# The transpositions of the normed rows and the query and key products of a transformer tower, one slot later in a hand-written order of work

## The chip, the cores and the metric

The kernel runs on one core of one Trainium2 chip. Four of the core's engines compute: PE (matrix products), DVE (vector work), ACT (activation functions) and POOL (elementwise work off the main path); SP only issues DMAs. Each engine runs its own list of instructions in order, and a semaphore is the only thing that makes one engine wait for another. The metric is the device time of one execution, in microseconds (us).

## What is computed

A batch of 32 sequences of 128 tokens goes through a four-layer transformer tower (width 256, 16 heads of 16, hidden width 1024), then through one attention layer with rotary embedding, and then through a mixture-of-experts layer with given indices. Cut to what the change touches:

```python
for l in range(L):                                   # L = 4
    h = _layernorm(x, ln1_w[l], ln1_b[l])
    q = (h @ wq[l]).reshape(b, t, H, HD)
    k = (h @ wk[l]).reshape(b, t, H, HD)
    v = (h @ wv[l]).reshape(b, t, H, HD)
    scores = jnp.einsum('bthd,bshd->bhts', q, k) * scale
    scores = jnp.where(causal_mask, scores, -jnp.inf)
    attn = jax.nn.softmax(scores, axis=-1)
    ctx = jnp.einsum('bhts,bshd->bthd', attn, v).reshape(b, t, D)
    x = x + (ctx @ w_proj[l] + b_proj[l])
    h2 = _layernorm(x, ln2_w[l], ln2_b[l])
    x = x + jax.nn.relu(h2 @ w1[l] + b1[l]) @ w2[l] + b2[l]
```

## The kernel before

The 32 sequences are eight groups of four. A group in a layer is an instance, and an instance passes three stages in three steps that follow each other. In step n, stage A works on instance n, stage B on instance n-1 and stage C on instance n-2. There are 32 tower instances (four layers of eight groups), so steps 0 to 31 do stage A for the tower; the eight rotary instances follow with a table of their own, and the experts come last.

- Stage A norms the group's rows on DVE (`stats`, `normalise`, tile a_x), transposes them in two halves on PE (uses "t" 0 and 1, L757, into the one bank ps_a), and forms the query ("q" 0, 1) and key ("k" 0, 1) products of the transposed rows (L765, six matmuls each, again into ps_a). The value products ("v", L746) stand in slots 0 and 1 of the next step. After each use ACT copies the bank to a 16-bit high part and DVE forms the low part from the bank and the high part (L1063 for t, L1066 for q and k); only then may PE overwrite ps_a. SP writes finished queries to DRAM (stack_d) and reads them back in the layout of the scores (qs), and does the same with the keys (ks).
- Stage B is attention, in 16 units of four heads, one unit in each of a step's 16 slots. For a unit, PE forms scores (L703, L706), DVE takes their maxima (L1032), ACT writes them as shifts (L597), PE forms the transposed scores with the shift added (L717, L718), ACT exponentiates (L626), POOL forms the low part (L529), and PE multiplies with the values (L732, L733). Scores run two slots ahead, so that slots 14 and 15 already hold the first two units of instance n, which need the queries and keys that SP has read back.
- Stage C joins the contexts, transposes them ("ct" 0, 1: L776 in slots 2 and 3), projects them ("pj" 0, 1: L787 in slots 4 and 5), adds the result to x on DVE (L1154), norms again (c_x, in slot 6 on DVE), transposes ("t" of stage C, both in slot 7, L792), and runs the feed-forward products (f1, L840, two in each of slots 8 to 11; f2, L849, in slots 12 to 15).

What sets the order is written by hand: for each stage a table lists (kind, half, slot), and each engine's program walks the slots and emits what the tables place there. Within a slot every engine has a fixed order of its own:

- PE: v uses, A uses, transposed scores of slot s (unit s), scores of unit s+2, products with values of unit s-2, C uses.
- ACT: v uses, A uses, shift of unit s+1, exponentials of unit s, C uses.
- DVE: v uses, A uses, maxima of unit s+2, contexts (every second slot), in slots 0 and 1 the norm of stage A, then C uses, then the residual and the statistics of the second norm.

The waits in front of the uses that matter here are these:

```python
wait(pe, a_free, UA + k)                 # PE, each A use: the one before has its low part
pe.wait_ge(a_xn, n * GB + GB)            # PE, t 0: the four normed rows are there
pe.wait_ge(shifted, b * UNITS + u + 1)   # PE, transposed scores: the shift of unit u
pe.wait_ge(c_free, UC + 2)               # PE, pj 0: low parts of both ct
pe.wait_ge(st_k, i * STACK_K + STACK_K)  # PE, first scores of an instance: keys read back
```

Of the kernel before, what the change touches and what calls it, by code (L numbers as in the profile page):

```python
# [69 lines left out]
SCORE = 1.0 / (WS * WS * 16.0)  # L70


A_TOWER = [("t", 0, 3), ("t", 1, 4), ("q", 0, 5), ("q", 1, 6), ("k", 0, 7), ("k", 1, 8), ("v", 0, 0), ("v", 1, 1)]
A_ROTARY = [("t", 0, 2), ("t", 1, 3), ("q", 0, 4), ("qs", 0, 4), ("q", 1, 5), ("qs", 1, 6),
            ("k", 0, 7), ("ks", 0, 8), ("k", 1, 9), ("ks", 1, 10), ("v", 0, 0), ("v", 1, 1)]

# [15 lines left out]
def tower_model_kernel(nc, ids, tok_emb, pos_emb, wq, wk, wv, w_proj, b_proj, ln1_w, ln1_b, ln2_w, ln2_b,  # L92
# [147 lines left out]
    def ua(n, rotary):  # L240
        return n * 12 - 4 * TOWER if rotary else n * 8
# [47 lines left out]
    def uses(table, slot):  # L289
        return [(k, kind, j) for k, (kind, j, at) in enumerate(table) if at == slot]  # L290

    def v_uses(B, slot):

        return [u for u in uses({"t": A_TOWER, "r": A_ROTARY, None: []}[B], slot) if u[1] == "v"]

    def a_uses(A, slot):
        return [u for u in uses({"t": A_TOWER, "r": A_ROTARY, None: []}[A], slot) if u[1] != "v"]

# [386 lines left out]
    def _(pe):  # L685
        mm = nc.tensor.matmul

        def step(n, par, ga, gc, la, lc, A, B, C, prep):
# [32 lines left out]
            def times_v(i, pi, u):  # L721
# [3 lines left out]
                if u in (0, UNITS // 2):  # L725
                    pe.wait_ge(a_free, ua(i, B == "r") + (len(A_ROTARY) if B == "r" else len(A_TOWER)) - int(u == 0))
                if u % 2 == 0:
# [137 lines left out]
        def bias_products_c(n, l):  # L865

            pe.wait_ge(s_ldc, l * LOADS_C + LOADS_C)
            pe.wait_ge(a_free, ua(n, False) + len(A_TOWER) - 2)
            for kt in range(KD):
# [411 lines left out]
```

## Time and profile before

| | |
|---|---|
| median of 3 runs | 2763.73 us (2763.01 to 2768.22) |
| span of the profiled execution | 2762.2 us |
| median less that span | 1.5 us |
| PE busy | 2363.5 us, 86% of the span |
| DVE busy | 1983.9 us, 72% |
| ACT busy | 1664.1 us, 60% |
| POOL busy | 1214.5 us, 44% |

The span runs from the first to the last instruction of the profiled execution. The table gives no time of that execution beyond its span; the runs are timed apart, and their median stands 1.5 us above the span. Busy shares are means over the whole program: in a steady tower step the slots from 8 on differ much from those before, so the rows below are read by stretch.

### The profile page before, as it was taken

The numbers are of one execution on the slowest core, as the hardware profiler recorded it, in microseconds if no ns is written. First come the engines' busy times: TensorE is split into PE (matmuls) and PEld (weight loads), VectorE is DVE, ScalarE is ACT, GpSimd is POOL, SyncE is SP. The second block draws the span as 40 slices with busy tenths as digits, with TensorE's granted clock in tenths as the row PEclk, the third lists the DMA queues.
The fourth block names the chain that finished last, engine by engine and source line by source line (L and its number), as shares of the span: only waits on it lengthen the run. The fifth ranks groups of instructions, "written<-read, shape, count | busy, mean of one in ns | idle before, by whom it ended". The sixth has DMA issues, their size and how long they took to land.

```text
span 2762.2 us, 68104 instructions
## 1 busy us (share of the span) xinstructions
PE 2363.5 (86%) x22960; PEld 1762.1 (64%) x22960; DVE 1983.9 (72%) x3969; ACT 1664.1 (60%) x4088; POOL 1214.5 (44%) x1469
## 2 busy tenths in 40 slices
PE   3698999988899998899999888999886666579999
PEld 1566667766666776666667666666655444456688
DVE  3777776777777777777777777777776667557763
ACT  1566766657676666666666566666555556576610
POOL 4454444435444544544454444444443445752000
PEclk8899999999999999999999999999998888889999
DMA  6332332233233223323332232233123223433300
GB/s 148 76 68 61 73 55 47 47 64 82 50 76 61 50 47 63 82 48 65 65 58 47 62 56 48 61 67 61 36 48 65 55 54 77 73 120 124 107 9 24
DMA packets 171532, 178.04 MB, mean 64 GB/s; under 512 B 37136, under 2 KB 145552, under 8 KB 171152
## 3 DMA queue, kind: packets, MB, share of 16 engines
q1 hardware_dynamic: 167056, 164.77, 28.1%
q0 software_dynamic: 4096, 8.53, 1.1%
q8 instruction: 199, 3.26, 0.5%
q14 instruction: 181, 1.48, 0.2%
HBM read 125.01 MB, written 48.23 MB: 63 GB/s over the span
## 4 chain that ended last, share of the span: by engine, by line
PE 62%; DVE 16%; issue 11%; ACT 5%; DMA 3%; POOL 2%; DVEq 1%; SPq 1%; ACTq 0%; POOLq 0%
PE ps_c L840 14%; PE ps_c L849 12%; PE ps_a L765 4%; PE ps_c L929 4%; DVE a_x L954 3%; PE ps_a L746 3%; PE ps_st L849 3%; PE ps_s L703 3%; PE ps_s L706 3%; PE ps_st L717 3%; PE ps_st L718 3%; DVE negm L1032 3%; PE ps_c L787 2%; PE ps_a L757 2%; DVE c_x L954 1%
## 5 line engine op out<-in xcount | busy, mean ns | idle before, releaser
L529 POOL TENSOR_TENSOR pr_lo<-pr 128x512 f16<-128x512 f32 x640 | 695.0, 1086 | 1124.5 <-ACT pr L626 1051.7
L597 ACT ACTIVATE shift<-mask_ts,negm 128x128 bf16<-128x128 bf16 x2560 | 811.7, 390 | 199.5 <-DVE negm L1032 199.0
L1032 DVE TENSOR_REDUCE negm<-ps_s 128x4 f32<-128x512 f32 x640 | 436.8, 683 | 267.9 <-PE ps_s L706 267.1
L626 ACT ACTIVATE pr<-ps_st 128x512 f32<-128x512 f32 x640 | 371.4, 580 | 107.7 <-PE ps_st L718 107.6
L717 PE MATMUL ps_st<-ident,shift 128*128 128x128 bf16 x2560 | 375.5, 227 | 45.8 <-ACT shift L597 45.7
L840 PE MATMUL ps_c<-c_xt,w1s 128*128 128x512 f16 x1728 | 401.1, 383 | 9.6 <-DVE act L1122 4.8
L718 PE MATMUL ps_st<-qs,ks 128*128 128x128 f16 x2560 | 375.4, 226 | 4.1 <-issue 4.1
L849 PE MATMUL ps_c<-w2s,hid 128*128 128x256 f16 x3072 | 356.1, 272 | 0.2
L717 PEld LDWEIGHTS ps_st<-ident,shift 128*128 128x128 bf16 x2560 | 259.9, 102 | 91.6 <-ACT shift L597 52.5
L703 PE MATMUL ps_s<-mask_ts,ident 128*128 128x512 bf16 x640 | 257.4, 402 | 64.7 <-DMA ks<-stack_d 49.0
L849 PEld LDWEIGHTS ps_c<-w2s,hid 128*128 128x128 f16 x3072 | 290.7, 98 | 33.8
L718 PEld LDWEIGHTS ps_st<-qs,ks 128*128 128x128 f16 x2560 | 261.1, 102 | 46.4 <-issue 6.0
L840 PEld LDWEIGHTS ps_c<-c_xt,w1s 128*128 128x128 f16 x1728 | 159.9, 98 | 188.6 <-issue 9.4
L706 PE MATMUL ps_s<-ks,qs 128*128 128x256 f16 x1280 | 258.4, 285 | 0.0
L1122 DVE TENSOR_SCALAR act<-ps_c,b1c 128x512 f32<-128x512 f32 x256 | 186.3, 745 | 68.4 <-ACT hid L646 68.3
L646 ACT ACTIVATE hid<-ps_c,b1c 128x512 f16<-128x512 f32 x256 | 175.5, 687 | 95.1 <-PE ps_c L840 88.3
L732 PE MATMUL ps_o<-vs,pr 128*128 128x33 f16 x2560 | 215.6, 180 | 19.0 <-DVE o_hl L1040 16.0
L765 PE MATMUL ps_a<-a_xt,wa 128*128 128x512 f16 x768 | 190.9, 385 | 26.5 <-DVE qk_hl L1066 23.6
L732 PEld LDWEIGHTS ps_o<-vs,pr 128*128 128x128 bf16 x2560 | 190.9, 99 | 35.1 <-issue 19.9
L733 PE MATMUL ps_o<-vs,pr_lo 128*128 128x33 f16 x2560 | 212.0, 178 | 0.0
L514 POOL TENSOR_TENSOR x<-x,row 128x256 f32 (+1 forms) x256 | 191.0, 746 | 0.0
L706 PEld LDWEIGHTS ps_s<-ks,qs 128*128 128x128 f16 x1280 | 131.2, 103 | 85.3 <-issue 16.5
(127 smaller groups left out, 3865.1 us busy)
## 6 DMA issues: line engine op xcount, KB each, us to landing
stack_d<-qk_hl SPq DMA_DIRECT2D x80, 512.0 KB, 2.8
qs<-stack_d SPq DMA_DIRECT2D x160, 256.0 KB, 5.0
ks<-stack_d SPq DMA_DIRECT2D x320, 128.0 KB, 5.0
raw_f<-in_L_tok_w_dram SPq DMA_DIRECT2D x8, 1024.0 KB, 6.0
raw_f<-in_L_ffn_W_dram SPq DMA_DIRECT2D x8, 1024.0 KB, 5.3
pr<-in_L_ffn_W_dram SPq DMA_DIRECT2D x7, 1024.0 KB, 6.1
out_dram<-x SPq DMA_DIRECT2D x8, 512.0 KB, 3.1
tokens_d<-c_x SPq DMA_DIRECT2D x4, 512.0 KB, 6.1
```

What stands on the lines that cost most here:

```text
L529: nc.gpsimd.tensor_tensor(pr_lo[:, s % 4].rearrange("p h t -> p (h t)"), flat, hi_view(flat), ALU.subtract).then_inc(p_lo, 1)
L597: last = nc.scalar.activation(shift[:, u % 2, h, :], mask_ts[:, :], ACT.Identity, bias=negm[:, u % 4, h:h + 1])
L626: nc.scalar.activation(pr[:, s % 4], ps_st[s % 2][:], ACT.Exp, scale=SCORE).then_inc(p_exp, 1)
L703: mm(dst[:], ident16[:], mask_ts[:, :].unsqueeze(1).broadcast_to([P, 4, T]), start=True, stop=False)
L706: last = mm(dst[:, 2 * z:2 * z + 2, :], qs[:, pi, p, tok(bb)], ks[:, pi, p, :, tok(bb)], start=False, stop=z == 1)
L717: mm(dst[:, h, :], shift[:, u % 2, h, :], ident16[:], start=True, stop=False)
L718: last = mm(dst[:, h, :], ks[:, pb, p, h % 2, tok(bb)], qs[:, pb, p, tok(bb)], start=False, stop=True)
L732: mm(dst, hi_view(pr[:, u % 4, h, :]), v, start=True, stop=False)
L765: last = mm(ps_a[:, :], w, a_xt[:, kt, hx, :], start=z == 0, stop=z == len(terms) - 1)
L840: last = mm(bank[:, :], w[:, hw, kt, P * j:P * j + P], c_xt[:, kt, hx, :], start=z == 0, stop=z == len(terms) - 1)
L849: last = mm(bank[:, D * i:D * i + D], hid[:, hx, kt, T * bb:T * bb + T], w[:, hw, kt, :], start=z == 0, stop=z == len(terms) - 1)
L1032: V.tensor_reduce(negm[:, u % 4, :], ps_s[u % 2][:], AX_X, ALU.max, negate=True).then_inc(mx, 1)
```

## The change

In the table of stage A for the tower, t, q and k each move one slot later; v stays where it is. The rotary table is not touched.

```diff
-A_TOWER = [("t", 0, 3), ("t", 1, 4), ("q", 0, 5), ("q", 1, 6), ("k", 0, 7), ("k", 1, 8), ("v", 0, 0), ("v", 1, 1)]
+A_TOWER = [("t", 0, 4), ("t", 1, 5), ("q", 0, 6), ("q", 1, 7), ("k", 0, 8), ("k", 1, 9), ("v", 0, 0), ("v", 1, 1)]
```

No instruction is added or taken away. On SP and POOL the order stays the same. ACT's list at the end of slot 2 and in slot 3 of a steady step (cxt is the transposed contexts, L640 their high part; shift the negated maxima, pr the exponentials, a_xt the transposed normed rows):

```order
 L637 ISA
 L640 ACTIVATE cxt<-ps_c 128x512
+L594 REGISTER_ALU
+L597 ACTIVATE shift<-mask_ts,negm 128x128 x4
+L626 ACTIVATE pr<-ps_st 128x512
+L637 REGISTER_ALU
+L640 ACTIVATE cxt<-ps_c 128x512
 L608 ISA
 L610 ACTIVATE a_xt<-ps_a 128x512
```

The high part of t 0 (L610), which came first in slot 3, now stands behind the shift, the exponentials and the second ct of that slot.

DVE's list in slot 5 (c_mv are the statistics of the second norm, taken in slot 4; qk_hl the queries and keys, negm the maxima):

```order
 L948 BN_AGGR c_mv<-c_st 128x2 x2
 L1061 REGISTER_ALU
-L1066 SCALAR_TENSOR_TENSOR qk_hl<-ps_a,bqk,qk_hl 128x512
+L1063 TENSOR_TENSOR a_xt<-ps_a,a_xt 128x512
 L1031 REGISTER_ALU
 L1032 TENSOR_REDUCE negm<-ps_s 128x4
```

Where the low part of q 0 stood now stands the low part of t 1; every later low part of stage A moves up by one place in the same way.

PE's list at the end of slot 8 and the start of slot 9 (L840 are the first feed-forward products, L765 here is the second key product, L717 the transposed scores of slot 9):

```order
 L795 REGISTER_ALU
 L840 MATMUL ps_c<-c_xt,w1s 128x512 x12
+L255 REGISTER_ALU
+L765 MATMUL ps_a<-a_xt,wa 128x512 x6
 L713 REGISTER_ALU
 L717 MATMUL ps_st<-ident,shift 128x128
```

The last key product, which stood in front of slot 8's transposed scores, now stands behind slot 8's feed-forward products.

## Rows read from the trace of the kernel before

**Rows 1.** Head of the page.

```profile
span 2762.2 us, 68104 instructions
```

**Rows 2.** Waits, whole program: who waited for whom, total us, times, longest us.

```profile
PE ps_a L757 <- DVE a_x L954: 69.8, 36, 5.0
```

**Rows 3.** Timeline of PE, step 11: start us, us, what, idle before and its releaser.

```profile
682.95 0.63 PE L776 MATMUL ps_c<-cst,cx 128*128 128x128 f32 x4 [0.98 <-POOL cx L510]
684.79 0.66 PE L757 MATMUL ps_a<-cst,a_x 128*128 128x128 f32 x4 [1.22 <-DVE a_x L954]
685.29 0.22 PE L717 MATMUL ps_st<-ident,shift 128*128 128x128 bf16 x1
...
686.37 0.63 PE L776 MATMUL ps_c<-cst,cx 128*128 128x128 f32 x4
686.86 0.66 PE L757 MATMUL ps_a<-cst,a_x 128*128 128x128 f32 x4
687.35 0.22 PE L717 MATMUL ps_st<-ident,shift 128*128 128x128 bf16 x1
...
689.04 1.47 PE L787 MATMUL ps_c<-wp,cxt 128*128 128x256 f16 x12 [0.45 <-DVE cxt L1117]
...
700.15 1.09 PE L792 MATMUL ps_c<-cst,c_x 128*128 128x128 f32 x8 [0.51 <-DVE c_x L954]
701.08 1.46 PE L765 MATMUL ps_a<-a_xt,wa 128*128 128x512 f16 x6
702.37 0.22 PE L717 MATMUL ps_st<-ident,shift 128*128 128x128 bf16 x1
...
724.98 0.38 PE L703 MATMUL ps_s<-mask_ts,ident 128*128 128x512 bf16 x1
```

**Rows 4.** Timeline of ACT, step 11, slot 3.

```profile
685.98 1.26 ACT L597 ACTIVATE shift<-mask_ts,negm 128x128 bf16<-128x128 bf16 x4
687.15 0.58 ACT L626 ACTIVATE pr<-ps_st 128x512 f32<-128x512 f32 x1
687.62 0.59 ACT L640 ACTIVATE cxt<-ps_c 128x512 f16<-128x512 f32 x1
```

**Rows 5.** Timeline of DVE, step 11, slots 1 to 6.

```profile
681.33 3.41 DVE L954 TENSOR_SCALAR a_x<-x,a_mv,a_rs 128x256 f32 x4
684.66 0.68 DVE L1032 TENSOR_REDUCE negm<-ps_s 128x4 f32<-128x512 f32 x1
...
688.85 0.68 DVE L1063 TENSOR_TENSOR a_xt<-ps_a,a_xt 128x512 f16<-128x512 f32 x1
...
690.79 0.69 DVE L1154 SCALAR_TENSOR_TENSOR x<-ps_c,x 128x512 f32 x1 [0.66 <-PE ps_c L787]
...
692.70 0.75 DVE L1066 SCALAR_TENSOR_TENSOR qk_hl<-ps_a,bqk,qk_hl 128x512 f16<-128x512 f32 x1
...
697.85 2.25 DVE L954 TENSOR_SCALAR c_x<-x,c_mv,c_rs 128x256 f32 x4 [0.21 <-POOL c_rs L504]
```

**Rows 6.** Windows, slots 2 to 7 of steps 2 to 31: us, busy by engine, PEclk.

```profile
680.72:702.37 21.65, 17.96 (x186) 13.27 (x187) 19.87 (x41) 15.51 (x40) 13.18 (x18) 1.00 0.11 38
...
1348.55:1371.12 22.57, 19.43 (x187) 14.44 (x187) 19.96 (x41) 15.71 (x40) 13.34 (x18) 0.92 0.10 36
...
sum 671.18, PE 569.80 PEld 423.52 DVE 601.60 ACT 463.88 POOL 390.09; mean PE 18.99 PEld 14.12 DVE 20.05 ACT 15.46 POOL 13.00
```

**Rows 7.** Window over slots 8 to 13 of step 11, same columns (first PE).

```profile
702.37:724.53 22.16, 22.16 (x212) 15.08 (x210) 17.14 (x31) 17.44 (x43) 10.92 (x14) 1.00 0.61 109
```

**Rows 8.** Timeline of PE, step 22, slot 3.

```profile
1354.91 1.09 PE L776 MATMUL ps_c<-cst,cx 128*128 128x128 f32 x4
```

**Rows 9.** Timeline of SP, step 11: the keys' write and their eight reads.

```profile
704.24 0.38 SPq L390 DMA_DIRECT2D stack_d<-qk_hl  x1
708.60 4.90 SPq L404 DMA_DIRECT2D ks<-stack_d  x8
```

**Rows 10.** The key reads' line, L404: from issue to landing.

```profile
DMA to landing us min/median/max: 2.7/5.0/7.4
```

## The prediction

> **What bounds the kernel now.** I read the page first, then the waits of the whole program, then one steady step on PE, DVE and ACT side by side, and at last windows over the same slots of all steady steps. The span is 2762.2 us [rows 1]. The change concerns steps 0 to 31; of these the 30 steps 2 to 31 have all three stages, and the sum is made over them.
>
> A steady step falls into two parts. From slot 8 on PE has no wait: over slots 8 to 13 of step 11 it is busy 22.16 of 22.16 us, with DVE at 17.14 and ACT at 17.44 [rows 7]. Any product added there lengthens the step by its whole duration. In slots 2 to 7 PE is busy 17.96 of 21.65 us and DVE 19.87, so DVE is the fuller engine [rows 6]. The change takes one product from the part where PE waits and puts it into the part where PE is full.
>
> One of PE's waits in the first part is that of t 0 for the normed rows: 69.8 us in 36 waits over the program [rows 2], 1.22 us in step 11 [rows 3]. The change moves t 0 behind slot 3's other work, so the question is what is late next.
>
> **The change worked through step 11.** From rows 3, start to start: four transpositions take 686.86 to 687.35, 0.49 us. A slot's attention work (transposed scores, scores, products with values) takes 685.29 to 686.37, 1.08 us. A query or key product takes 701.08 to 702.37, 1.29 us [rows 3].
>
> PE now: ct 0 starts at 682.95, as before. The attention work of slot 3 may follow at 683.44, because its shift stood before the norm on DVE; ct 1 follows at 684.52, and t 0 comes at 685.01 [rows 3]. The normed rows end at 681.33 + 3.41 = 684.74 [rows 5], so the wait of 1.22 us is gone and t 0 ends at 685.50. Before, slot 4's attention work began at 687.35 [rows 3].
>
> What is late next is the shift of unit 4. DVE takes that maximum only after the whole norm, from 684.66, and ends it at 685.34 [rows 5]. Before, ACT did the high part of t 0 first and began the shift at 685.98; now that high part stands behind, and the shift can begin at about 685.38, which is 0.60 us earlier [rows 4]. It takes 1.26 us, so PE can go on at about 686.70: a wait of 1.20 us stands where t 0's wait of 1.22 us stood, one slot further on. The removed wait is turned into another wait, not into time.
>
> From there the 0.60 us runs along a chain. The exponentials and the high part of ct 1 follow the shift on ACT at 687.15 and 687.62 [rows 4]; then come DVE's low part of ct 1 and PE's pj 0, which waits for it, at 689.04 [rows 3]. All these move 0.60 us forward, pj 0 to 688.44. The residual of pj 0 moves from 690.79 to 690.19, and behind it, after the statistics, DVE finds the low part of t 1 (0.68 us) where the low part of q 0 (0.75 us) began at 692.70 [rows 5]. That makes 0.60 + 0.07 = 0.67 us. The low part of q 0 then stands where q 1's stood, at no difference, and the second norm moves from 697.85 to 697.18 [rows 5]. PE's transpositions of it, which wait for it, move from 700.15 to 699.48, and the attention work of slot 8 from 702.37 to 701.70 [rows 3].
>
> So at slot 8 the step is 0.67 us early. But before, all of q and k was done by then; now the second key product is still to run, between slots 8 and 9, and costs 1.29 us on a PE that has no wait [rows 3, 7]. Net 1.29 - 0.67 = 0.62 us lost in a step. For 30 steps that is **+18.6 us**. Its bounds: 0 if the chain above gives back all of the product, and 1.29 x 30 = 38.7 us if none of the 0.67 us arrives.
>
> **The clock.** The 30 windows over slots 2 to 7 sum to 671.18 us [rows 6]. Ten of them stand at full clock (2.4 GHz) within 0.1 us of step 11's 21.65 us; the other 20 have a granted clock of 0.85 to 0.93, as step 22's 22.57 us at 0.92 [rows 6]. In step 22 ct 1 in slot 3 takes 1.09 us against 0.63 us in step 11 [rows 3, 8], so it lies in a stretch at 1.2 GHz, and what stands just before that stretch is PE idle twice close together around ct 0, 0.98 and 1.22 us as step 11 shows them [rows 3]. The whole excess is 671.18 - 30 x 21.65 = 21.7 us, part of it the weights' preparation in three steps. In the change ct 0's wait stays, but slot 3's work follows it at once and the second wait comes 2.1 us of work later. Then falls of the clock should get rarer in slots 2 and 3. They may come back in slots 4 to 6, where the waits now lie (1.20 us before slot 4, about 0.6 before pj 0, and a longer wait of q 1 for q 0's low part in slot 6). The bounds are nothing and all of the 21.7 us; I take two thirds, **-14.5 us**, because the pair of waits that precedes the falls is pulled apart in each step.
>
> Rows price one such fall at 22.57 - 21.65 = 0.92 us, since part of the slow stretch lies under waits of PE anyway [rows 6]. The Trainium skill, TensorE: Matmul & The Clock Gate, section Terms, puts the penalty at the throttled time times the share of pulses that is missing. By that rule the same stretch, a granted share of 0.92 over 22.57 us, would be worth 0.08 x 22.57 = 1.8 us, and all 20 falls 36 us. The row decides here; what the rule would make of the sum is the second rival below.
>
> **The keys.** SP's write of the keys is issued at 704.24, 1.87 us after slot 8's start, and its reads from 708.60 to 713.50 [rows 3, 9]. A read lands 5.0 us after its issue in the median and 7.4 at most [rows 10], so the last is there between about 718.1 and 720.9, and the first scores that need it start at 724.98 [rows 3]: 4.1 to 6.9 us to spare. The key product now ends a slot later, which is 22.16 / 6 = 3.7 us, and its low part stands behind slot 8's feed-forward work on DVE, for which I put 0.6 us and at most 1.4 (two operations of the size of 0.68 us [rows 5]). What is left lies between -1.0 and +2.6 us. I take it as hidden, at no cost; if that cover were gone, it would cost up to 1.0 us x 30 = 30 us. The queries are written two slots before the keys and have more to spare. On SP no other DMA stands between these in a steady step, and the load of w2 in a layer's second step waits for slot 12 anyway.
>
> The Trainium skill, DMA: Bandwidth & Descriptors, section Rules for kernel authors, says to issue a DMA early, compute, and wait late. The change does the contrary by one slot; by that rule what it can cost is the third rival, and by the rows above it costs nothing until the margin is used up.
>
> **What else moves.** ACT's high part of k 1 now stands ahead of slot 9's shift, and DVE's low part ahead of slot 9's maximum; the attention behind them has PE's two feed-forward products of slot 9 as cover (ACT 17.44 and DVE 17.14 of 22.16 us [rows 7]); were that gone, it would cost under 0.75 us a step. In step 0 nothing else stands between A's uses, and in step 1 PE also does no stage C; I count nothing for either, and at most one slot, 3.7 us, for step 1.
>
> **Sum.** 18.6 - 14.5 = +4.1 us on the span of 2762.2: 2766.3. The median of the runs is 1.5 us above that span, so **2767.8 us**. Its own range, with all or none of the clock's excess returned, is 2761 to 2782. A difference under 0.2%, 5.5 us, is about what a measurement of this kernel cannot tell from no change.
>
> **The rivals.**
> - *The removed wait is gained.* If the shift of unit 4 were ready by the end of t 0 (685.50), nothing would take the wait's place, and 1.22 x 30 = 36.6 us would go: 2727 us. For it speaks that the wait is real in 36 steps [rows 2]; against it, that the maximum for that shift begins only when the norm ends [rows 5]. It decides if the shift ends before 685.50. Chance 0.11.
> - *The clock stays up and is worth its full price.* The same +18.6 us, but all 20 falls go and each was worth 1.8 us, half of a slow stretch: 18.6 - 36 = -17, 2746 us. It gains as soon as more than 10 such falls go. The rows price a fall at half of that [rows 6]. This is the page's rule on the penalty. Chance 0.06.
> - *The keys come late.* The first scores in slot 14 wait about 1.0 us for DMA in each step, on top of the forecast: up to 2798 us, about 2783 if every second step waits. For it: the margin is nearly used up [rows 3, 9, 10]. Against it: the bound takes the longest landing every time. Chance 0.11.
> - *Nothing changes.* PE has the same work in a step and its waits only change places; the 0.67 us and the clock together give back the 1.29 us: 2763.7 us. Chance 0.12.
>
> **Numbers.** The forecast has 0.60. Of it 0.31 lies above 2769.2, 0.27 within 0.2% of 2763.7, and 0.02 below. Slower: 0.31 + 0.11 = 0.42. Same: 0.27 + 0.12 = 0.39. Faster: 0.11 + 0.06 + 0.02 = 0.19. The range 2755 to 2786 leaves out the first rival, most of the second and the worse half of the third, together about 0.2.
>
> **What would show it.** In the trace after: t 0 without a wait for a_x; a wait of about 1.2 us of PE for the shift in front of slot 4; the second norm about 0.67 us earlier against the step's start; slots 8 and 9 together 1.29 us longer, with PE full; fewer windows of slots 2 to 7 below full clock; no wait for ks in front of slot 14. The prediction is wrong if the shift's wait does not appear, if the clock falls as often as before, or if PE waits for ks.

## The result and the profile after

The changed kernel takes 2759.16 us, the median of 12 runs (2754.86 to 2762.95), against 2763.41 us for the kernel before in 12 runs on the same chip. The ratio is 0.9979 with an interval of 0.9971 to 0.9988: by the ratio 5.8 us faster (3.3 to 8.0; the two medians are 4.2 us apart), a gain at the edge of what this kernel's measurement tells. 2767.8 us was predicted, a loss of 4.1 us. The profiled execution's span is 2758.6 us, 3.6 below [rows 1].

The waits of the whole program, which answer to [rows 2], and the timelines of step 11 show that nearly every mechanism came as forecast. The waits (total us, times, longest us):

```profile
PE ps_st L717 <- ACT shift L597: 76.4, 89, 4.0
...
PE ps_s L703 <- DMA ks<-stack_d: 49.8, 5, 19.3
...
PE ps_a L757 <- DVE a_x L954: 33.6, 8, 4.9
```

t 0's wait for the normed rows fell from 69.8 us in 36 waits to 33.6 in 8, all of them in the steps that do stage A for the rotary instances. What came instead is the first row, the shift. PE in step 11 (start us, us, what, idle before and its releaser):

```profile
681.12 0.64 PE L776 MATMUL ps_c<-cst,cx 128*128 128x128 f32 x4
681.59 0.60 PE L757 MATMUL ps_a<-cst,a_x 128*128 128x128 f32 x4
683.33 0.23 PE L717 MATMUL ps_st<-ident,shift 128*128 128x128 bf16 x1 [1.13 <-ACT shift L597]
...
685.05 1.47 PE L787 MATMUL ps_c<-wp,cxt 128*128 128x256 f16 x12 [0.48 <-DVE cxt L1117]
...
692.89 1.47 PE L765 MATMUL ps_a<-a_xt,wa 128*128 128x512 f16 x6 [1.05 <-DVE qk_hl L1066]
695.79 1.09 PE L792 MATMUL ps_c<-cst,c_x 128*128 128x128 f32 x8 [0.35 <-DVE c_x L954]
...
701.69 1.46 PE L765 MATMUL ps_a<-a_xt,wa 128*128 128x512 f16 x6
```

t 0 runs straight behind ct 1, and 1.13 us of waiting stand in front of slot 4, where 1.20 was forecast. q 1's longer wait for q 0's low part came too, 1.05 us (L765 at 692.89). The last row is the second key product, now behind a feed-forward product of slot 8. DVE in the same step:

```profile
677.95 3.41 DVE L954 TENSOR_SCALAR a_x<-x,a_mv,a_rs 128x256 f32 x4
681.28 0.68 DVE L1032 TENSOR_REDUCE negm<-ps_s 128x4 f32<-128x512 f32 x1
...
686.80 0.69 DVE L1154 SCALAR_TENSOR_TENSOR x<-ps_c,x 128x512 f32 x1 [0.65 <-PE ps_c L787]
...
688.56 0.69 DVE L1063 TENSOR_TENSOR a_xt<-ps_a,a_xt 128x512 f16<-128x512 f32 x1
...
693.65 2.09 DVE L954 TENSOR_SCALAR c_x<-x,c_mv,c_rs 128x256 f32 x4 [0.21 <-POOL c_rs L504]
```

The maximum of unit 4 (681.28) still stands behind the whole norm; the shift hangs on it. The windows answer to [rows 6] and [rows 7]: slots 2 to 7 of steps 11, 13 and 22, the sum of all 30 such stretches, then slots 8 to 13 of step 11 (us; busy us of PE, PEld, DVE, ACT, POOL; granted clock):

```profile
677.34:698.02 20.68, 16.68 (x181) 12.60 (x182) 18.90 (x40) 14.91 (x39) 13.06 (x18) 1.00 0.03 9
...
798.04:818.72 20.68, 18.08 (x180) 13.92 (x181) 18.90 (x40) 14.91 (x39) 13.05 (x18) 0.92 0.02 9
...
1345.39:1367.45 22.06, 18.34 (x180) 13.75 (x181) 18.98 (x40) 14.91 (x39) 13.27 (x18) 0.92 0.03 9
...
sum 630.34, PE 510.28 PEld 383.98 DVE 573.70 ACT 443.18 POOL 387.56; mean PE 17.01 PEld 12.80 DVE 19.12 ACT 14.77 POOL 12.92
...
698.02:721.46 23.44, 23.44 (x218) 15.65 (x217) 17.91 (x32) 18.12 (x44) 10.91 (x14) 1.00 0.69 130
```

The first part of a step, slots 2 to 7, fell from 21.65 to 20.68 us; slots 8 to 13 rose from 22.16 to 23.44, with PE busy in every microsecond of it. Of the 30 first parts 6 stand below full clock; 20 did before. A fall has no fixed price: step 22 takes 1.2 us more than the even steps at full clock beside it (20.88 us), but step 13, with the same granted clock of 0.92, takes no longer than step 11.

Where the 3.6 us lie is seen when step 1 and the 30 steady steps are cut out whole, before and after (us first, granted clock third from the end):

```profile
67.08:127.03 59.95, 41.70 (x382) 32.40 (x380) 42.93 (x67) 33.10 (x89) 25.23 (x25) 0.81 0.33 71
127.03:1945.11 1818.08, 1648.74 (x16501) 1231.85 (x16500) 1378.80 (x2695) 1195.38 (x3004) 865.48 (x1080) 0.97 0.30 60
```

```profile
68.46:122.16 53.70, 39.88 (x381) 30.58 (x380) 41.70 (x67) 32.26 (x88) 24.69 (x24) 0.83 0.35 79
122.16:1942.60 1820.44, 1636.01 (x16503) 1213.17 (x16500) 1368.48 (x2695) 1195.84 (x3004) 862.54 (x1082) 0.98 0.29 60
```

The 30 steps, on which the whole prediction was spent, changed by +2.36 us. Step 1, which it counted as nothing, changed by -6.25 us.

### The profile page after: what moved, and what is told of

Read it like the earlier page. It is cut to its first block, busy times and chain, and to the rows that moved or that the text cites. A ratio compares the mean times of both kernels' runs of the same rounds, so it can differ in the third digit from the quotient of the medians.

```text
span 2758.6 us, 68104 instructions
## 1 busy us (share of the span) xinstructions
PE 2344.5 (85%) x22960; PEld 1737.2 (63%) x22960; DVE 1973.7 (72%) x3969; ACT 1663.3 (60%) x4088; POOL 1211.8 (44%) x1469
## 4 chain that ended last, share of the span: by engine, by line
PE 57%; DVE 19%; issue 13%; ACT 4%; POOL 3%; DMA 3%; DVEq 1%; SPq 1%; ACTq 0%; POOLq 0%
PE ps_c L840 14%; PE ps_c L849 12%; PE ps_c L929 4%; PE ps_a L765 4%; DVE negm L1032 3%; PE ps_a L746 3%; PE ps_st L849 3%; DVE a_x L954 3%; PE ps_s L703 2%; PE ps_s L706 2%; PE ps_st L718 2%; PE ps_st L717 2%; PE ps_c L787 2%; DVE x L1154 2%; ACT shift L597 1%
## 5 line engine op out<-in xcount | busy, mean ns | idle before, releaser
L717 PE MATMUL ps_st<-ident,shift 128*128 128x128 bf16 x2560 | 370.3, 225 | 76.4 <-ACT shift L597 76.4
L840 PE MATMUL ps_c<-c_xt,w1s 128*128 128x512 f16 x1728 | 403.1, 385 | 9.5 <-DVE act L1122 4.8
L717 PEld LDWEIGHTS ps_st<-ident,shift 128*128 128x128 bf16 x2560 | 256.4, 101 | 124.6 <-ACT shift L597 89.3
L703 PE MATMUL ps_s<-mask_ts,ident 128*128 128x512 bf16 x640 | 254.8, 398 | 66.1 <-DMA ks<-stack_d 49.8
L840 PEld LDWEIGHTS ps_c<-c_xt,w1s 128*128 128x128 f16 x1728 | 160.6, 98 | 190.9 <-issue 13.6
L765 PE MATMUL ps_a<-a_xt,wa 128*128 128x512 f16 x768 | 191.2, 386 | 42.2 <-DVE qk_hl L1066 39.7
L732 PEld LDWEIGHTS ps_o<-vs,pr 128*128 128x128 bf16 x2560 | 189.7, 98 | 39.8 <-issue 14.7
L1154 DVE SCALAR_TENSOR_TENSOR x<-ps_c,x 128x512 f32 (+1 forms) x144 | 99.1, 688 | 120.5 <-PE ps_c L849 94.8
```

The source lines that it names most:

```text
L703: mm(dst[:], ident16[:], mask_ts[:, :].unsqueeze(1).broadcast_to([P, 4, T]), start=True, stop=False)
L717: mm(dst[:, h, :], shift[:, u % 2, h, :], ident16[:], start=True, stop=False)
L732: mm(dst, hi_view(pr[:, u % 4, h, :]), v, start=True, stop=False)
L765: last = mm(ps_a[:, :], w, a_xt[:, kt, hx, :], start=z == 0, stop=z == len(terms) - 1)
L840: last = mm(bank[:, :], w[:, hw, kt, P * j:P * j + P], c_xt[:, kt, hx, :], start=z == 0, stop=z == len(terms) - 1)
```

## The experiments

The theory after this comparison has three parts. (a) The gain lies in step 1, where the clock falls less under the bias products. (b) In the steady steps the order costs 11 to 13 us and the clock gives back as much. (c) What bounds the first part of a steady step is the chain norm, maximum of unit 4, shift, on DVE. The rivals: the gain lies in the steady steps; a fall of the clock is worth twice as much, or nothing; PE's products bind. All times below are medians, with ratio and interval against the kernel before in the same session.

### The order changed in step 1 alone, and everywhere but there

```
# in part; A_LATE is the new table. The second kernel has the two tables swapped
+def a_uses(A, slot, n):
+    late = isinstance(n, int) and n == 1
```

> The table of the change is used in step 1 alone; every other step keeps the order of before. Theory: nearly all of the change's gain lies in step 1, whose time fell by 6.25 us between the two traces, so this kernel gains about 5 to 6 us, ratio near 0.998. Rival: the 6 us of step 1 are chance of one profile and the gain comes from the steady steps; then this kernel is within 1 us of before.

> The table of the change is used in every step but step 1, which keeps the order of before. Theory: the 30 steady steps lose about 0.4 us each, 12 us, to the key product in PE's full part and get 12 to 14 us back because the clock seldom falls in slots 2 to 7; so this kernel is 1 to 2 us above before or equal to it. Rival: the steady steps gain by themselves, and this kernel is about 4 us faster than before, like the whole change.

Step 1 alone: 2761.65 us, ratio 0.9987 (0.9975 to 0.9999), 3.6 us faster (0.3 to 6.9). All but step 1: 2763.64 us, ratio 0.9993 (0.9984 to 1.0003), between 4.4 faster and 0.8 slower. The two gains, 3.6 and 1.9, sum to 5.5; the whole change's is 5.8. Step 1 of the first, and the 30 steady steps of the second:

```profile
66.66:119.45 52.79, 38.75 (x383) 28.85 (x381) 40.74 (x67) 33.27 (x89) 26.04 (x25) 0.85 0.37 81
```

```profile
126.02:1941.99 1815.97, 1632.46 (x16502) 1212.27 (x16500) 1367.99 (x2695) 1194.91 (x3004) 862.30 (x1080) 0.98 0.30 60
```

Step 1 is 7.2 us shorter in its profile, as in the change, and the steady steps are 2.1 us shorter where the change's own were 2.4 longer. Single profiles differ in the rest: the steady steps of the first kernel, which have the order of before, came out 3.7 us shorter than before's, and all that follows them, also unchanged, 5.3 us longer. Step 1 does not vary so: it took 59.95, 59.91, 59.77 and 59.65 us in four kernels that keep its order of before, and 53.70 and 52.79 with the new one. So the gain in step 1 is real. In the steady steps there is none that the times tell from zero, though they allow up to 4.4 us, as the rival had it; the forecast of +4.1 lies outside the interval.

### PE kept busy in its two waits, with the order of before

```
# in part: the fills and the waits behind them
+def fill(count):
+    for z in range(count):
+        mm(ps_a[:, 0:P], ident16[:], ident16[:], start=True, stop=True)
 # c_use, ct 0, the 24 steps that prepare no weights
+    pe.wait_ge(a_free, UA)
+    fill(12)
     pe.wait_ge(o_ctx, c * 8 + 8)
 # a_use, t 0, the same steps
+    fill(16)
     pe.wait_ge(a_xn, n * GB + GB)
```

> Before, with 12 small products of the identity in front of ct 0 and 16 in front of t 0 in the 24 tower steps that prepare no weights; PE computes in its two waits instead of idling, and its results go unused to a bank that t 0 overwrites. Theory: the falls of the clock in slots 2 to 7 go, at 0.92 us each or a little under, so the kernel gains 10 to 20 us. First rival: each fall is worth 1.8 us, the gain is 30 us or more. Second rival: the low clock in slots 2 to 7 costs nothing because DVE is the bound there, and the time stays within 3 us of before.

2754.05 us, ratio 0.9961 (0.9947 to 0.9974): 10.8 us faster (7.2 to 14.7). The 30 first parts, and the 30 steps whole:

```profile
sum 657.66, PE 588.32 PEld 443.07 DVE 598.15 ACT 461.30 POOL 390.46; mean PE 19.61 PEld 14.77 DVE 19.94 ACT 15.38 POOL 13.02
...
129.16:1933.81 1804.65, 1663.33 (x17174) 1248.86 (x17172) 1376.44 (x2695) 1193.32 (x3004) 865.74 (x1081) 0.99 0.31 60
```

The 30 first parts sum to 13.5 us less; in step 11, which was at full clock before, nothing moved. Only 5 of them are below full clock now, all among the six that prepare weights and were not filled; those six took 1.5 us more. The 24 filled ones lost all of their 15 falls and took 15.0 us less: about 0.9 us for a window that had stood at 0.92, the row's price [rows 6], and 1.6 for the two that had stood at 0.85.

The Trainium skill, TensorE: Matmul & The Clock Gate, section Terms, prices a fall by the throttled time and the missing share, which gives an estimate of 1.8 us here. The runs show half of that: in step 22 PE was busy 1.47 us longer than in step 11, but the stretch was only 0.92 us longer [rows 6], since part of the slow work went into PE's waits.

This kernel also prices the order alone, since neither it nor the kernel with the order changed in all steps but step 1 has many falls (5 and 7 first parts): 1815.97 - 1804.65 = 11.3 us for 30 steps, 0.38 us a step. Two profiles of one order differ by some 4 us, so it is not known better than that.

### Only the key products one slot later

```
# the table of before, in part
-..., ("q", 1, 6), ("k", 0, 7), ("k", 1, 8), ...
+..., ("q", 1, 6), ("k", 0, 8), ("k", 1, 9), ...
```

> Before, with only the two key products one slot later (8 and 9); the transpositions and the query products stay. It prices the two terms of the sum apart: the product that moves into PE's full part costs its whole 1.29 us a step, and nothing of the chain ahead of the second norm moves. Theory: slots 8 to 14 get 1.29 us longer and slots 2 to 7 keep their time, so the kernel is 30 to 39 us slower than before less 0 to 6 us that step 1 gives back: 2790 to 2802 us; the difference to the whole change, 26 to 40 us, is what the chain and the clock gave. Rival: PE has room in its second part after all, the product costs under half, and the kernel is within 15 us of before.

2863.81 us, ratio 1.0366 (1.0352 to 1.0380): 101 us slower, far beyond either expectation. PE in slots 7 and 8 of step 11, then DVE:

```profile
727.93 1.95 PE L792 MATMUL ps_c<-cst,c_x 128*128 128x128 f32 x8 [2.19 <-DVE c_x L954]
729.67 2.32 PE L765 MATMUL ps_a<-a_xt,wa 128*128 128x512 f16 x6
```

```profile
724.90 2.97 DVE L954 TENSOR_SCALAR c_x<-x,c_mv,c_rs 128x256 f32 x4 [0.21 <-POOL c_rs L504]
```

The product was not only work: it covered PE's wait for the second norm. Without it PE waits 2.19 us instead of 0.51 [rows 3], the clock falls to 1.2 GHz behind the wait in every step (30 of 30 first parts below full clock), and the transpositions and the key product behind it take 1.95 and 2.32 us where they take 1.09 and 1.46. The norm itself takes 2.97 us instead of 2.25 [rows 5], with two operations of POOL beside it (1.04 and 1.08 us) where there was one. The 30 first parts sum to 733.96 us, 62.8 more than before, although each holds one product less; that leaves 38 of the 101 us for the rest of the steps, about the product's duration (1.29 x 30 = 38.7; slots 8 to 13 of step 11 take 23.44 us, 1.28 more than before). The expectation took the product's cost as its duration and left out its cover. In the change the cover stays, because q 1 follows into slot 7.

### The first norm behind the maximum of unit 4

```
-if s == 1 and A:
+if A and s == (2 if A == "t" else 1):
     wait(dve, a_ready, UA - 2)
     normalise(ln_a, n, ga)
```

> The change, with the first norm's four operations on DVE one slot later in tower steps, behind the maximum of unit 4 instead of ahead of it. Theory: PE's wait of 1.13 us for the shift of unit 4 hangs on that maximum; it shrinks to a wait of t 0 for the norm of about 0.5 us, so a steady step gains about 0.6 us and the kernel 15 to 18 us against the change. Rival: the chain through DVE's work of slots 2 to 6 is full in any case, the norm delays the low parts of ct instead, and the kernel stays within 3 us of the change or gets slower.

> The order of before, with the first norm's operations on DVE behind the maximum of unit 4, as the late norm had them on the change. Theory: in the order of before t 0 waits for the norm and all of slot 3 stands behind it, so the norm's 0.6 us of delay goes into the step: 10 to 18 us slower than before. Rival: the place of the norm alone makes the gain of the late norm, and this kernel is about 20 us faster than before.

On the change: 2740.42 us, ratio 0.9916 (0.9903 to 0.9929), 23 us faster than before and 17 more than the change. On the order of before: 2790.51 us, ratio 1.0100 (1.0085 to 1.0116), 28 us slower. PE of both, step 11, the one on the change first:

```profile
674.13 0.66 PE L757 MATMUL ps_a<-cst,a_x 128*128 128x128 f32 x4 [0.39 <-DVE a_x L954]
674.62 0.22 PE L717 MATMUL ps_st<-ident,shift 128*128 128x128 bf16 x1
```

```profile
693.77 1.12 PE L757 MATMUL ps_a<-cst,a_x 128*128 128x128 f32 x4 [1.94 <-DVE a_x L954]
```

The same move of one instruction group gains 17 us in the one order and loses 28 in the other. In the new order the maximum comes first and the wait for the shift is gone; t 0 waits 0.39 us instead. In the old order t 0 waits 1.94 us instead of 1.22, and the clock falls (1.12 us for the four transpositions). Part (c) of the theory stands: in the new order the shift's place behind the norm was what bound the first part; PE's products are the same in both and did not. The loss on before is larger than the 10 to 18 us expected. Its first parts at full clock are 0.7 us longer, which makes 21 of the 31 us that all 30 of them gained in length; the rest are longer falls of the clock (22 windows, nine of them at 0.80 to 0.86, where before had 20 and three).

### The norm in two halves

```
 if s == 1 and A:
-    normalise(ln_a, n, ga)
+    normalise(ln_a, n, ga, None, range(2 if A == "t" else GB))
+if s == 2 and A == "t":
+    normalise(ln_a, n, ga, None, range(2, GB))
```

> The change, with two of the first norm's four operations in slot 1 and two behind the maximum of unit 4 in slot 2. In the late norm t 0 still waited 0.39 us for the norm, and the shift of unit 4 began only after ACT's copy of ct 0, 1.6 us after its maximum ended, so the maximum has that much room. Theory: t 0's wait goes too, and the kernel is 5 to 11 us faster than the late norm's 2740 us. Rival: DVE is full in these slots whatever the order, and the time stays within 3 us of 2740.

2742.01 us, ratio 0.9926 (0.9912 to 0.9939): the same as the late norm. The expected 5 to 11 us did not come; the rival, no gain, held. DVE of the split norm, and of the late norm:

```profile
670.83 1.63 DVE L954 TENSOR_SCALAR a_x<-x,a_mv,a_rs 128x256 f32 x2
...
672.98 1.95 DVE L954 TENSOR_SCALAR a_x<-x,a_mv,a_rs 128x256 f32 x2
```

```profile
671.07 3.01 DVE L954 TENSOR_SCALAR a_x<-x,a_mv,a_rs 128x256 f32 x4
```

The halves together take 3.58 us, the whole takes 3.01, and slot 2 starts at 670.22 and 669.37: in both the norm ends 4.71 us after it. The same work on DVE took longer, and POOL computed beside it nearly without a pause. Whether that was the reason is what the next edit tries.

### POOL's additions of the bias row later

```
-ROW1_SLOTS = (1, 2, 3, 4)
+ROW1_SLOTS = (3, 3, 4, 4)
```

It was put on the change, on before, on the late norm and on the split norm.

> The change, with POOL's four additions of the projection's bias row in slots 3, 3, 4 and 4 of a step instead of 1, 2, 3 and 4; two of them then no longer run beside the first norm on DVE. In the traces one of the norm's operations takes 0.40 us where POOL is idle and 0.82 us in the median where POOL computes all the time beside it. Theory: the norm of 3.41 us gets 0.5 to 1.0 us shorter, the maximum of unit 4 behind it comes as much earlier, PE's wait of 1.13 us for the shift of unit 4 shrinks by it, and the kernel gains 15 to 30 us on the change (to 2730 to 2745 us). Rival: POOL does not set the norm's length, or its other work moves up beside the norm; the time stays within 3 us of the change.

> Before, with the same four additions of POOL in slots 3, 3, 4 and 4. Theory: the norm of 3.41 us gets 0.5 to 1.0 us shorter, t 0's wait of 1.22 us for it shrinks by as much, and some falls of the clock behind the wait go too: 15 to 35 us faster than before (2729 to 2749 us). Rival: as on the change, nothing within 3 us.

> The change with the late norm and the late additions of POOL together. Theory: in the late norm t 0 still waited 0.39 us; the shorter norm takes that wait away, and no more, since the shift of unit 4 then waits for ACT: 8 to 12 us faster than the late norm's 2740 us. Rival: DVE, busy without a pause behind the norm, hands on all that the norm gets shorter, 0.5 to 1.0 us a step, and the gain is 15 to 30 us.

> The change with the split norm and the late additions of POOL together. In the split norm the norm ended no earlier than in the late norm, 4.71 us after slot 2's start in both, because its two halves took 1.63 + 1.95 us beside POOL against 3.01 in one piece. Theory: with POOL's additions gone from there the split norm ends earlier than the late one, t 0 does not wait, and the time is that of the late norm with late additions or up to 5 us below it. Rival: the split norm is no better for it, and the time stays at 2740 us.

| kernel | median us | ratio (interval) | norm in step 11, us |
|---|---|---|---|
| on the change | 2745.53 | 0.9929 (0.9911 to 0.9946) | 3.13 |
| on before | 2756.54 | 0.9971 (0.9959 to 0.9982) | 3.14 |
| on the late norm | 2723.86 | 0.9852 (0.9832 to 0.9871) | 2.18 |
| on the split norm | 2718.01 | 0.9836 (0.9814 to 0.9858) | 1.63 + 0.99 |

The first two gained less than expected, 14 us on the change and 8 on before: the norm got only 0.28 us shorter, since POOL's other work moved up beside it. 0.27 us in 30 steps is the 8 us. Of the 14, the first parts give 8.4 (630.34 less 621.90); where the rest lies was not taken apart. On the late norm POOL computes for only 1.5 us of the norm, which takes 2.18 us instead of 3.01, and the gain is 17 us, not 8 to 12: DVE runs without a pause behind the norm and hands on 0.75 of the 0.83 us in step 11 (its first part falls from 20.14 to 19.39 us), as the rival had it. On the split norm the second half takes 0.99 us instead of 1.95, and t 0's waits for the norm fall from 30 to 9, none of them in a steady step, as expected. DVE and POOL on the late norm:

```profile
664.61 2.18 DVE L954 TENSOR_SCALAR a_x<-x,a_mv,a_rs 128x256 f32 x4
666.71 0.68 DVE L1117 TENSOR_TENSOR cxt<-ps_c,cxt 128x512 f16<-128x512 f32 x1
```

```profile
664.49 0.46 POOL L510 TENSOR_TENSOR cx<-o_hl 128x128 f32<-128x128 f32 x1
665.14 1.18 POOL L529 TENSOR_TENSOR pr_lo<-pr 128x512 f16<-128x512 f32 x1 [0.20 <-ACT pr L626]
668.07 1.04 POOL L529 TENSOR_TENSOR pr_lo<-pr 128x512 f16<-128x512 f32 x1 [1.75 <-ACT pr L626]
```

The last kernel is the best version: 45 us (1.6%) below before, some 40 below the change. A first part of a step takes 19.45 us there; its interval overlaps that of the kernel above it, so the split's own worth, 4 us, is not shown.

### PE kept busy in step 1, with the order of before

```
 # e5: step 1, bank ps_c, which stage C leaves unused there
+    fill(14)    # slot 8
+    fill(14)    # slot 9, ahead of the products with the values
+    fill(42)    # slot 10, likewise
 # e14: the 42 of slot 10 alone;  e13: 70 in step 0, slot 10
```

> Before, with small products of the identity in step 1 alone, in the places where PE waits there: 14 in slot 8, 14 in slot 9, 42 in slot 10, to a bank that stage C leaves unused in step 1. The order of work is that of before. Theory: step 1 gained in the change because the key products fill PE's waits of slots 8 to 10, so that the clock does not fall to 1.2 GHz under the 36 bias products of slot 11's start (2.05 + 6.83 us before, 1.11 + 4.96 after); this kernel then shows those products in 6 us or less and step 1 shorter by 2.5 to 5 us. Rival: it is the order of the work and the waits for the split of the projection's weights on DVE; then the clock may stay up, but step 1 gains under 1 us.

> Before, with 42 small products in slot 10 of step 1 alone, in front of the products with the values that waited 2.54 us for DVE; slots 8 and 9 stay as they were. Theory: this one long wait makes the clock fall under the bias products, so they take about 6 us as with all three fills, and step 1 is shorter by 2.5 to 3.5 us. Rival: it takes the waits of slots 8 and 9 too; the products keep their 8.9 us and step 1 its length.

> Before, with the 70 small products in step 0, where PE waits 18.5 us for the first keys in any case, so that they can neither lengthen the work nor change step 1. Theory: two programs with the same work differ by 1 to 3 us in their times through what happens at the starts of the loop's steps, so this kernel lies up to 0.1% from before in either direction, as the products in step 1 did (0.12% slower although their step 1 was shorter). Rival: the time is that of before to within 1 us, and the products in step 1 cost something of their own that their step's trace does not show.

All three: 2767.28 us, ratio 1.0012 (1.0002 to 1.0021), slower. Slot 10 alone: 2758.13 us, ratio 0.9978 (0.9965 to 0.9990), 6.1 us faster (2.8 to 9.7). 70 in step 0: 2773.77 us, ratio 1.0035 (1.0021 to 1.0048), 9.7 us slower, far more than the 0.1% expected, with a step 1 as before. The bias products of step 1 on PE, first in before, then with slot 10 filled (busy us, mean ns), with step 1 whole behind them:

```profile
L873 PE MATMUL ps_a<-raw_v,raw_f 128*128 128x1 f32 x32 | 6.8, 348 | 0.0
L870 PE MATMUL ps_a<-raw_p,bv 128*128 128x256 f32 x4 | 2.1, 669 | 0.0
```

```profile
L880 PE MATMUL ps_a<-raw_v,raw_f 128*128 128x1 f32 x32 | 3.6, 247 | 0.0
L877 PE MATMUL ps_a<-raw_p,bv 128*128 128x256 f32 x4 | 1.1, 400 | 0.0
```

```profile
65.89:122.50 56.61, 42.59 (x424) 33.36 (x422) 43.17 (x67) 32.68 (x89) 25.78 (x25) 0.80 0.34 76
```

So the long wait of slot 10 (2.54 us for DVE, which splits the projection's weights) lets the clock fall; filled alone, the 36 products take 4.7 us instead of 8.9, and step 1 is 3.3 us shorter, both as its expectation had it or better. With all three fills the products take 6.0 us and step 1 is just as short, 56.61 us, yet the kernel is slower. What it lost shows outside step 1, and in the kernel with 70 products in step 0 as well. At the start of step 28, PE, before's row first and then that kernel's:

```profile
1707.28 1.47 PE L746 MATMUL ps_a<-wa,a_xt 128*128 128x256 f16 x12 [1.76 <-issue]
```

```profile
1710.61 2.72 PE L746 MATMUL ps_a<-wa,a_xt 128*128 128x256 f16 x12 [5.41 <-issue]
```

Step 28 begins the second round of the loop over the last steady steps. With 70 more instructions ahead of the loops PE waits there, and at step 30, 5.3 to 5.9 us for nothing that the profile shows, in both kernels that have them, and the products behind run at the lower clock; with 42 more (1.73 us) it does not. The two waits are 7.8 us longer together than before's in the kernel with 70 in step 0, which with the slow products behind them is of the size of the 9.7 us; but its 30 steady steps are only 5.2 us longer in the profile, so the account does not close. Why 70 do it and 42 do not was not tried. The change has as many instructions as before, and its waits at the two places are 1.82 and 2.12 us, before's 1.76 and 1.80; behind the second its products too ran slow (2.53 us).

## Why the prediction was wrong

The time lies inside the stated range, but a loss was forecast and the kernel gained.

**The step that failed is the one on step 1**, of which the prediction said: "I count nothing for either, and at most one slot, 3.7 us, for step 1", in a paragraph that prices losses alone; none of its rows lies in that step. Step 1 gained 6.2 us in the change's profile and 7.2 with the new order there alone, 3.6 in the times (0.3 to 6.9). This term turned the sign: in the profiles it and the +2.4 of the 30 steps make -3.9, and the span changed by -3.6. Before, both key products were done by slot 8, and PE waited 0.87, 1.00 and 2.54 us in slots 9 and 10 before 36 bias products, which took 8.9 us, most of it at 1.2 GHz (granted clock 0.58 over 98.60 to 110.95). PE in step 1, before and after:

```profile
96.35 0.23 PE L717 MATMUL ps_st<-ident,shift 128*128 128x128 bf16 x1 [0.87 <-ACT shift L597]
...
98.60 0.23 PE L717 MATMUL ps_st<-ident,shift 128*128 128x128 bf16 x1 [1.00 <-ACT shift L597]
...
102.20 0.19 PE L732 MATMUL ps_o<-vs,pr 128*128 128x33 f16 x1 [2.54 <-DVE o_hl L1040]
```

```profile
95.43 1.47 PE L765 MATMUL ps_a<-a_xt,wa 128*128 128x512 f16 x6 [1.22 <-DVE qk_hl L1066]
...
98.84 0.23 PE L717 MATMUL ps_st<-ident,shift 128*128 128x128 bf16 x1 [0.87 <-ACT shift L597]
...
100.86 0.18 PE L732 MATMUL ps_o<-vs,pr 128*128 128x33 f16 x1 [0.97 <-DVE o_hl L1040]
```

The new order puts the key products into slots 8 and 9; PE then waits 0.87 and 0.97 us in slot 10, and the 36 products take 6.1 us. From slot 8's attention work to the bias products the time is the same, 8.17 and 8.09 us, with one product more in it: step 1 has waits there that took it in, where a steady step has none. The slot-10 fill shows the part of the bias products apart from the order; it gives 3.3 of the 6.2 us. Of the rest, 2.7 us lie in slots 2 to 7, which hold that product no more (1.3 us) and where t 0's wait of 3.4 us became waits for shifts of 1.7 and 0.7 us; that part was not taken apart.

**The product in the full part**: 1.29 forecast, 1.28 found. Right.

**The chain's 0.67 us** was mis-sized; it is 0.97 in step 11. Start to start from slot 2, the shift, pj 0 and the residual came 0.61 us earlier, as forecast (0.60). Behind the residual the low part of t 1 begins 1.76 us later, where q 0's began 1.91 us later, because q 0's had also waited for its high part, which ACT ended at 692.67 in before: 0.15 more. With the shorter operation (0.06) the norm begins 0.82 us earlier, and itself takes 2.09 us instead of 2.25, another 0.16. So the order costs 1.28 - 0.97 = 0.31 us in step 11, 0.38 in the mean, 11.3 us and not 18.6. ACT, before:

```profile
691.98 0.69 ACT L616 ACTIVATE qk_hl<-ps_a,bqk 128x512 f16<-128x512 f32 x1 [1.64 <-PE ps_a L765]
```

**The clock's -14.5 us** was about right, as far as the runs show: falls left 14 of 20 first parts, and the fill gave 15.0 us for 15 of them in the order of before. Its two thirds were a guess, though. In the sum this and the order cancel: +4.1 forecast, +2.4 and -2.1 in two profiles.

**The turned wait** came as forecast, 1.13 for 1.20 us; the prediction's own times give 1.14 (685.38 + 1.26 - 685.50). **The keys** stayed hidden: PE's wait for them is 49.8 us in 5 waits, 49.0 before. The reads are issued by 712.67 in step 11, and a read lands 7.3 us later at most, against first scores at 721.90: 1.9 us or more to spare, at the upper end of the forecast's -1.0 to +2.6. Part of that is luck: against slot 8's start the write came 5.5 us later, where the prediction put 5.1 at most, but the reads followed it sooner and were issued in 3.62 us instead of 4.90, and the first scores came 1.3 us later themselves, which the prediction did not count. The Trainium skill, DMA: Bandwidth & Descriptors, section Rules for kernel authors, says to issue a DMA early and wait for it late. Issuing the reads later than before cost nothing here. SP in that step:

```profile
705.42 0.38 SPq L390 DMA_DIRECT2D stack_d<-qk_hl  x1
709.05 3.62 SPq L404 DMA_DIRECT2D ks<-stack_d  x8
```

Of the rivals, the removed wait was not gained (nor was it 36.6 us: 27 of the 36 waits, 32.8 us, stood in the 30 steps), the keys were not late, and 14 falls went, but a fall was worth half of what that rival took. "Nothing changes" came nearest, for steady steps whose terms cancel, but not for step 1.

## What to carry to other kernels

Price the single steps at the edge of a pipeline like the steady ones: they have waits and weight preparations of their own, and a move that is neutral in thirty steps can gain or lose in one. Before you count a moved product at its duration, ask which wait it covered where it stood, and what PE's clock does when that wait lies bare. And when a removed wait turns into another, look at what the new one hangs on: here one group of four operations, moved by one slot on DVE, was worth three times the change.

## What the runs showed of the hardware

The norm's four operations on DVE take 3.41 us in the steady steps and 1.44 us in step 0 of the same kernel, where POOL has no arithmetic beside them. DVE in step 0:

```profile
20.92 1.44 DVE L954 TENSOR_SCALAR a_x<-x,a_mv,a_rs 128x256 f32<-128x256 f32 x4 [1.54 <-POOL a_rs L504]
```

The Trainium skill, SBUF — State Buffer, section Who interferes with whom, says that a tensor_scalar in a two-port mode and GpSimd contend for one pair of ports, and that the later one is held up until the other is done. The rows agree with contention: 3.41 and 3.01 us beside POOL at work nearly throughout, 2.18 us beside 1.5 us of its work, 1.44 beside none. Whether these operations ran in that mode, and which held which up, no run shows.

The price of a fall of PE's clock hangs on where the slow stretch lies: about 0.9 us in slots 2 to 7 of the order of before, and in those of the change nothing in step 13 and 1.2 us in step 22.

A third thing: 70 more instructions ahead of the loops lengthened PE's wait at two returns of a loop by 3.5 to 4.1 us each in two kernels, and the work behind them ran at the lower clock (12 products took 2.72 us instead of 1.47); 42 more did not.
